# A delta-rule layer's triangular inverse: products moved to four quadrants of TensorE, evacuation split between ScalarE and VectorE

## The chip, the cores and the metric

One core of one Trainium2 chip runs the whole program. The metric is the device time of one execution in microseconds (us). The kernel before was timed in three runs, and one further execution was recorded by the hardware profiler.

## What is computed

A transformer layer on two sequences of 1,024 tokens with 256 features, all in fp32: a LayerNorm, a gated delta-rule attention (16 key heads, 32 value heads of width 128), a residual, and then a mixture of 64 experts. The change lies in the attention alone. There the sequence is cut into chunks of 64 tokens, and for each chunk and each value head a 64 x 64 lower-triangular system is inverted:

```python
A = -(einsum('bhnid,bhnjd->bhnij', k_beta, kc) * decay) * strict   # 64 x 64
Tm = solve_triangular(eye - A, eye, lower=True, unit_diagonal=True)
u = einsum('bhnij,bhnjv->bhniv', Tm, v_beta)
...
v_new = u_i - kcd_i @ S ;  out_i = q_i*exp(g_i) @ S + attn @ v_new ;  S = S*exp(g_last) + k_i^T @ v_new   # chunk after chunk
```

Since A is strictly triangular, the inverse is the product (1 + A)(1 + A^2)(1 + A^4)(1 + A^8)(1 + A^16)(1 + A^32). It takes repeated squaring: six rounds, one after the other.

## The kernel before, in words

`delta_rule` (line 332) does the attention. It goes over 16 pairs of value heads that share a key head, and for each pair over 8 blocks of 128 tokens, so 128 blocks. A block has two steps (two chunks of 64 tokens), two batches and two heads, so eight 64 x 64 inverses. Head u=0 lies on partitions 0 to 63 and u=1 on partitions 64 to 127 of every tile.

Each engine runs its own instruction list in order, and the lists are written out by hand (the four functions called `body`, lines 664, 808, 954 and 1106). Between engines there are semaphores: an instruction that must wait holds up everything behind it on its engine. In one pass of the body, block n is finished, the inverse of block m = n + 1 is computed, and the projection and the convolution of block n + 2 are begun. The inverse's rounds stand among the other work so that something lies between two rounds.

TensorE's order in a pass (lines 668 to 707): `gram`, `keys_state`, `turn`, `project` K, `values`, `turn_u` (turns L into its transpose U), `project` Q, round 1 (`first_round`), `core`, `turn`, round 2 (`next_round`), `grow`, `project` V, round 3, `keys_state`, `project` V+1, round 4, `values`, `turn_core`, `project` Z, round 5, `core`, `grow`, `project` Z+1, `project_out`, `sum_squares`, `turn_core`, round 6, `project_out`. Each fp32 product shows as two matmul records, each with its own weight load.

A round holds, for each of the eight inverses, L and its transpose U (both squared in each round) and the running product PROD. In the rounds 2 to 4 one product of width 128 gives L^T [U | PROD] into bank 4 (line 569), and another of width 64 squares L into bank 5 (line 546). Round 1 has two products of width 64 (lines 554 and 546), round 5 has two (572 and 546) and round 6 one (572). Head 0 uses rows and columns 0 to 63 of the array and head 1 rows and columns 64 to 127: two quadrants in turn.

ScalarE (lines 810 to 832) copies U (line 767) and L (line 768) out of the two banks after each round (`take_ul`). VectorE adds the new product to the old one (`take_p`, line 898). GpSimd makes the first product, 1 + U (`first_product`, line 1067). A round waits for ScalarE's copies and for the running product of the round before it, but never for the product that the round just ended has made: the sum `take_p(m, 2)` must be there for round 3.

VectorE's order in a pass (lines 956 to 977): `make_r`, `make_l` (makes L, line 886), `take_p` 2, `convolve` 0, `update`, `take_p` 3, `make_r`, `convolve` 1, `take_p` 4, `silu`, `gate`, `convolve` 2, `take_p` 5, `convolve` 3, `update`, `add_y`, `take_ssq`, `gate`, `take_p` 6, `silu`, `silu_z`, `add_y`. Each `convolve` is three instructions of line 847 and waits for one tap of ScalarE (line 725).

ScalarE's order: `token_major`, `take_u`, `take_values`, `take_ul` 1, `core_squares` (line 778, waits for TensorE's `core`), `take_raw` 0 (a copy at line 721, then two taps at line 725), `take_ul` 2, `token_major`, `core_scaled`, `take_ul` 3, `tanh_conv`, `take_ul` 4, `take_raw` 1, `take_values`, `take_ul` 5, and the rest.

Of the kernel before, what the change touches and what calls it, by code (L numbers as in the profile page):

```python
# [12 lines left out]
P = 128  # L13
# [318 lines left out]
def delta_rule(nc, io, k, pairs):  # L332
# [7 lines left out]
    with ExitStack() as ctx:  # L340
        def sb(name, shape, dt=F32):
            return ctx.enter_context(nc.sbuf_tensor(name, shape, dt))

        bank = [ctx.enter_context(nc.psum_tensor(f"bank{i}", [P, 512], F32)) for i in range(8)]
# [25 lines left out]
        rounds = sb("rounds", [P, 2, 2 * B, 3, C])  # L370
        L_, U_, PROD = 0, 1, 2
# [24 lines left out]
            projected_kq projected_v projected_z ssq_summed grammed turned u_turned squared powered  # L396
# [3 lines left out]
            hist_done kq_squared rn_ready diffed dec_args qg_ready cols_ready q_steps p1_ready  # L400
            s_decayed f_steps f_ready u_copied""")
# [82 lines left out]
        def _(pe):  # L484
# [49 lines left out]

            def turn_u(m):
                before, this = in_register(pe, 5 * m + 1), in_register(pe, m + 1)
                ready()
                pe.wait_ge(s["ul_out"], before)
                pe.wait_ge(s["p_out"], before)
                pe.wait_ge(s["l_ready"], this)  # L540
                tiles(2 * B, lambda i, h: te.matmul(bank[4][h, i * P:i * P + C], rounds[h, 0, i, L_], k.ident[h, h],
                                                    start=True, stop=True)).then_inc(s["u_turned"], 1)

            def square_l(w):

                return tiles(2 * B, lambda j, h: te.matmul(bank[5][h, j * C:(j + 1) * C], rounds[h, w, j, U_], rounds[h, w, j, L_],  # L546
                                                           start=True, stop=True))

            def first_round(m):

                this = in_register(pe, m + 1)
                ready()
                pe.wait_ge(s["u_out"], this)
                tiles(2 * B, lambda j, h: te.matmul(bank[4][h, j * P:j * P + C], rounds[h, 0, j, L_], rounds[h, 0, j, U_],
                                                    start=True, stop=True))
                square_l(0).then_inc(s["squared"], 1)

            def next_round(m, i):


                w = (i - 1) % 2
                this, before, powers = (in_register(pe, x) for x in (m + 1, 5 * m + i, 5 * m + i - 1))
                ready()
                pe.wait_ge(s["ul_out"], before)
                if i == 2:
                    pe.wait_ge(s["p1_ready"], this)
                pe.wait_ge(s["p_out"], powers)
                if i < 5:
                    mm = tiles(2 * B, lambda j, h: te.matmul(bank[4][h, j * P:(j + 1) * P], rounds[h, w, j, L_], rounds[h, w, j, U_:],  # L569
                                                             start=True, stop=True))  # L570
                else:
                    mm = tiles(2 * B, lambda j, h: te.matmul(bank[4][h, j * P + C:(j + 1) * P], rounds[h, w, j, L_],
                                                             rounds[h, w, j, PROD], start=True, stop=True))
                mm.then_inc(s["powered"], 1)
                if i < 6:
                    square_l(w).then_inc(s["squared"], 1)
# [8 lines left out]
            def values(st, n, slot):  # L585
                this, powers, cores = in_register(pe, st + 1), in_register(pe, 5 * n + 6), in_register(pe, st + 1)
# [67 lines left out]
            first_round(0)  # L654
# [5 lines left out]
            for i in range(2, 7):  # L660
                next_round(0, i)
            sum_squares(1)

            def body(pair, rr, n, odd, crossing, last):
# [15 lines left out]
                first_round(m)  # L680
# [3 lines left out]
                next_round(m, 2)  # L684
# [4 lines left out]
                next_round(m, 3)  # L689
                keys_state(st + 1, slot + 1)  # L690
                project(rr2, V_ + 1, 1, 1, "projected_v")
                next_round(m, 4)
# [6 lines left out]
                next_round(m, 5)  # L699
# [6 lines left out]
                next_round(m, 6)  # L706
# [6 lines left out]
        def _(act):  # L713
# [44 lines left out]
            def take_u(m):  # L758
                act.wait_ge(s["u_turned"], m + 1)
                a.copy(rounds[:, 0, :, U_], bank[4][:].rearrange("p (b x) -> p b x", b=2 * B)[:, :, 0:C]).then_inc(s["u_out"], 1)  # L760

            def take_ul(m, i):
                act.wait_ge(s["squared"], 5 * m + i)
                if i == 2:
                    act.wait_ge(s["p1_ready"], m + 1)
                if i < 5:
                    a.copy(rounds[:, i % 2, :, U_], bank[4][:].rearrange("p (b x) -> p b x", b=2 * B)[:, :, 0:C]).then_inc(s["u_copied"], 1)  # L767
                mm = a.copy(rounds[:, i % 2, :, L_], bank[5][:, 0:2 * B * C].rearrange("p (b x) -> p b x", b=2 * B))  # L768
# [29 lines left out]
            take_ul(0, 1)  # L798
            token_major(0, 0, 1)
            take_raw(1, 1)  # L800
            for i in range(2, 6):
                take_ul(0, i)
# [5 lines left out]
            def body(pair, rr, n, odd, crossing, last):  # L808
# [4 lines left out]
                take_ul(m, 1)  # L813
# [4 lines left out]
                take_ul(m, 2)  # L818
                token_major(m, q, 1)
                core_scaled(st)  # L820
                take_ul(m, 3)
                tanh_conv(n + 2, 0)
                take_ul(m, 4)
                take_raw(n + 2, 1)
                take_values(st + 1)
                take_ul(m, 5)
# [11 lines left out]
        def _(dve):  # L838
# [40 lines left out]
            def make_l(m, q):  # L879
# [3 lines left out]
                for p in range(2):  # L883
                    for b in range(B):
                        i = p * B + b
                        mm = v.scalar_tensor_tensor(out=rounds[:, 0, i, L_], in0=bank[3][:, i * P:i * P + C], scalar=l_scale[:, p, b:b + 1],
# [6 lines left out]
            def take_p(m, i, q):  # L893
                dve.wait_ge(s["powered"], 5 * m + i - 1)
                if i < 5:
                    dve.wait_ge(s["u_copied"], 4 * m + i)
                out = inv[:, 2 * q:2 * q + 2].rearrange("p s b x -> p (s b) x") if i == 6 else rounds[:, i % 2, :, PROD]
                v.tensor_tensor(out, bank[4][:].rearrange("p (b x) -> p b x", b=2 * B)[:, :, C:], rounds[:, (i - 1) % 2, :, PROD],  # L898
                                ALU.add).then_inc(s["p_out"], 1)
# [37 lines left out]
            v.memset(credits[:, 5:6], 0.0).then_inc(s["p_out"], 1)  # L937
# [7 lines left out]
            make_l(0, 0)  # L945
            for t in range(4):
                convolve(1, t)
            for i in range(2, 7):
                take_p(0, i, 0)
# [4 lines left out]
            def body(pair, rr, n, odd, crossing, last):  # L954
# [28 lines left out]
        def _(pool):  # L983
# [80 lines left out]
            def first_product(m):  # L1064
                pool.wait_ge(s["p_out"], 5 * m + 1)
                pool.wait_ge(s["u_out"], m + 1)
                mm = g.tensor_tensor(rounds[:, 1, :, PROD], rounds[:, 0, :, U_], k.ident_half[:].unsqueeze(1).broadcast_to([P, 2 * B, C]), ALU.add)
                mm.then_inc(s["p1_ready"], 1)

# [645 lines left out]
```

## Time and profile before

| | us |
|---|---|
| median of three runs (lowest to highest) | 3919.32 (3917.12 to 3922.36) |
| the profiled execution, its own time | 3914.27 |
| its span, first to last instruction | 3912.5 |
| granted TensorE clock, mean over the span | 0.938 of full |

The span is what the trace shows; some 2 us of the execution's time lie around it. TensorE is named PE in the rows, its weight loads PEld; VectorE is DVE, ScalarE ACT and GpSimd POOL. A row of the timeline gives the start of a merged group of instructions, its length, engine, line, operation, the tiles (out<-in), the shape and the count; in brackets the idle time of the engine before it and what ended that.

### The profile page before, as it was taken

What the parts mean: (1) busy time and instruction counts of PE and PEld (TensorE: products, weight loads), DVE (VectorE), ACT (ScalarE), POOL (GpSimd) and SP (SyncE); (2) the same over time, 40 slices, a digit from 0 to 9 for tenths busy, and PEclk for the clock granted to TensorE, in tenths of its full rate; (3) what the DMA queues carried; (4) which work ended last, traced back from release to release, by engine and by line L of the source; (5) the groups of instructions that cost most, each with busy time, mean ns of one, the idle gap of its engine ahead of it and who ended that gap; (6) DMA issues with size and microseconds to landing.
All of it is one profiled execution on the core that took longest, in us unless ns stands there. A gap on an engine that the chain in (4) does not pass through costs nothing. (4 is left out here: it accounts for less than half of the span.)

```text
span 3912.5 us, 130075 instructions
## 1 busy us (share of the span) xinstructions
PE 3557.6 (91%) x47040; PEld 2834.0 (72%) x47040; DVE 2157.9 (55%) x5571; ACT 1862.6 (48%) x5771; POOL 1857.3 (47%) x4112
## 2 busy tenths in 40 slices
PE   2799999999999999999999999999999999956671
PEld 2687878787787878787878787877878787843560
DVE  2455655565555655565556555655556555667114
ACT  2455555555555555555555555555555555551000
POOL 1354445444454445444544454444544454440673
PEclk8899999999999999999999999999999999977555
DMA  9101010101010001011010101010100000001555
GB/s 117 37 16 25 16 29 17 27 14 25 20 25 16 25 21 22 19 22 24 16 25 17 29 17 28 13 25 20 25 16 25 21 22 21 20 19 27 129 132 113
DMA packets 113998, 124.76 MB, mean 32 GB/s; under 512 B 17140, under 2 KB 105684, under 8 KB 113236
## 3 DMA queue, kind: packets, MB, share of 16 engines
q1 hardware_dynamic: 107608, 113.78, 13.3%
q0 software_dynamic: 6144, 7.09, 1.2%
q8 instruction: 230, 3.77, 0.4%
q14 instruction: 16, 0.13, 0.0%
HBM read 103.00 MB, written 17.01 MB: 31 GB/s over the span
## 5 line engine op out<-in xcount | busy, mean ns | idle before, releaser
L898 DVE TENSOR_TENSOR rounds<-bank,rounds 128x256 f32<-128x256 f32 x516 | 218.2, 423 | 1064.2 <-ACT rounds L767 1063.3
L847 DVE SCALAR_TENSOR_TENSOR conv<-raw,conv_w,conv 128x256 f32<-128x256 f32 x1560 | 751.2, 482 | 47.2 <-ACT conv L725 10.1
L491 PE MATMUL bank<-xT,w_proj 128*128 (+1 forms) x2080 | 585.6, 405 | 45.3 <-DMA w_proj<-in_w_proj 45.3
L1080 POOL TENSOR_TENSOR core_ms<-core_ss,q_scale 128x2 f32<-128x2 f32 x256 | 50.4, 197 | 914.2 <-ACT squares L778 914.0
L491 PEld LDWEIGHTS bank<-xT,w_proj 128*128 128x128 f32 x2080 | 361.9, 194 | 121.1 <-issue 67.5
L1074 POOL TENSOR_TENSOR state_d<-state,s_dec 128x512 f32<-128x512 f32 x256 | 266.6, 1041 | 364.8 <-DVE state L918 350.8
L569 PE MATMUL bank<-rounds 64*64 64x128 f32 x6192 | 422.1, 275 | 4.2 <-DVE rounds L898 4.2
L569 PEld LDWEIGHTS bank<-rounds 64*64 64x64 f32 x6192 | 328.6, 132 | 111.2 <-issue 111.2
L546 PE MATMUL bank<-rounds 64*64 64x64 f32 x10320 | 407.3, 218 | 0.0
L752 ACT ACTIVATE vb<-bank,v_scale 128x128 f32<-128x128 f32 x516 | 163.7, 373 | 457.5 <-PE bank L522 453.5
L546 PEld LDWEIGHTS bank<-rounds 64*64 64x64 f32 x10320 | 373.8, 135 | 0.0
L767 ACT COPY rounds<-bank 128x256 f32<-128x256 f32 x516 | 189.9, 368 | 326.2 <-PE bank L546 322.6
L1022 POOL TENSOR_TENSOR rn<-ssq,pow_half 128x8 f32<-128x8 f32 x130 | 212.9, 1638 | 190.2 <-DVE ssq L876 190.2
L729 ACT ACTIVATE th<-conv 128x512 f32<-128x512 f32 x260 | 163.5, 629 | 282.9 <-DVE conv L847 282.9
L784 ACT ACTIVATE core_n<-bank,core_f 128x128 f32<-128x128 f32 x512 | 165.3, 387 | 256.0 <-POOL core_f L1088 256.0
L632 PE MATMUL bank<-w_out,gated 128*128 128x256 f32 x1024 | 272.4, 388 | 7.3
L491 PE MATMUL bank<-xT,w_z 128*128 (+1 forms) x1032 | 278.3, 392 | 0.0
L768 ACT COPY rounds<-bank 128x256 f32<-128x256 f32 x645 | 242.7, 376 | 25.3 <-PE bank L546 16.8
L725 ACT ACTIVATE conv<-raw,conv_w 128x256 f32<-128x256 f32 x520 | 236.1, 501 | 8.4
L905 DVE SCALAR_TENSOR_TENSOR r<-bank,ks_scale,vb 128x128 f32<-128x128 f32 x512 | 154.9, 344 | 151.1 <-PE bank L582 151.1
L1086 POOL TENSOR_TENSOR core_rs<-core_var,pow_half 128x2 f32<-128x2 f32 x256 | 212.4, 830 | 21.3
L1060 POOL TENSOR_TENSOR qg<-kkq,e_blk 128x128 f32<-128x128 f32 x516 | 219.1, 456 | 0.0
(280 smaller groups left out, 7190.7 us busy)
## 6 DMA issues: line engine op xcount, KB each, us to landing
e_blk<-e_rows SPq DMA_DIRECT2D x260, 128.0 KB, 3.9
g_blk<-g_rows SPq DMA_DIRECT2D x262, 64.0 KB, 3.0
w_gate_up<-in_w_gate_up SPq DMA_DIRECT2D x64, 192.0 KB, 2.9
w_proj<-in_w_proj SPq DMA_DIRECT2D x17, 512.0 KB, 4.0
table<-zeros_wide SPq DMA_DIRECT2D x32, 262.0 KB, 9.5
part<-table SPq DMA_DIRECT2D x32, 256.0 KB, 10.4
w_down<-in_w_down SPq DMA_DIRECT2D x16, 384.0 KB, 5.2
w_z<-in_w_proj SPq DMA_DIRECT2D x17, 256.0 KB, 3.0
```

Of the source, the lines that this page charges most:

```text
L491: mm = te.matmul(bank[bk][:, place * 2 * BLK:(place + 1) * 2 * BLK], w, k.xT[:, kt, bass.ds(rr * 2, 2)].rearrange("p c b i -> p b c i"), s ...
L546: return tiles(2 * B, lambda j, h: te.matmul(bank[5][h, j * C:(j + 1) * C], rounds[h, w, j, U_], rounds[h, w, j, L_], start=True, stop=True))
L569: mm = tiles(2 * B, lambda j, h: te.matmul(bank[4][h, j * P:(j + 1) * P], rounds[h, w, j, L_], rounds[h, w, j, U_:], start=True, stop=True))
L632: mm = te.matmul(bank[2][:, 0:H], gated[:, u].rearrange("p b i -> p (b i)"), w_out[:, u], start=(u == 0), stop=(u == 1))
L725: a.activation(conv[:, t], raw[:, t, :, 0:BLK], ACT.Copy, scale=conv_w[:, t, 0:1]).then_inc(s["tap_in"], 1)
L768: mm = a.copy(rounds[:, i % 2, :, L_], bank[5][:, 0:2 * B * C].rearrange("p (b x) -> p b x", b=2 * B))
L847: v.scalar_tensor_tensor(out=conv[:, t], in0=raw[:, t, :, w:w + BLK], scalar=conv_w[:, t, w:w + 1], in1=conv[:, t], op0=ALU.mult, op1=ALU. ...
L898: v.tensor_tensor(out, bank[4][:].rearrange("p (b x) -> p b x", b=2 * B)[:, :, C:], rounds[:, (i - 1) % 2, :, PROD], ALU.add).then_inc(s[" ...
L1022: g.tensor_tensor(rn[:].rearrange("p k s b -> p (k s b)"), ssq[:].rearrange("p k s b -> p (k s b)"), k.pow_half[:], ALU.pow).then_inc(s["r ...
L1060: mm = g.tensor_tensor(qg[:, 2 * q + p, b], twice(kkq[:, q, b, p, 2]), e_blk[:, :, b, p * C:(p + 1) * C], ALU.mult)
L1074: g.tensor_tensor(f(state_d), f(state), s_dec[:, slot].rearrange("p b u -> p (b u)").unsqueeze(2).broadcast_to([P, 2 * B, D]), ALU.mult).t ...
L1086: g.tensor_tensor(core_rs[:], core_var[:], k.pow_half[:, 0:B], ALU.pow).then_inc(s["f_steps"], 1)
```

## The change

The products of a round go to four quadrants of the array. A head's data sit in one half of the rows, and its output goes to either half of the columns, so batch 0 and batch 1 trade halves from round to round. Batch 0 is collected in one bank and batch 1 in another (`pair_bank`), U, L and PROD side by side. A round's product is now (1 + L) times PROD, by itself, with a new tile `plus_one` that holds 1 + L; so a full round has three products of width 64 in place of one of width 128 and one of width 64. ScalarE copies bank 0 (128x384) and VectorE copies bank 1, and VectorE then makes 1 + L. GpSimd's first product goes.

```diff
-        L_, U_, PROD = 0, 1, 2
+        rounds = sb("rounds", [P, 2, B, 2, 3, C])
+        plus_one = sb("plus_one", [P, B, 2, C])
+        U_, L_, PROD = 0, 1, 2
...
+            def units(fn):
+                for p in range(2):
+                    for u, b in ((0, 0), (1, 1), (1, 0), (0, 1)):
+                        mm = fn(b, p, u)
+                return mm
...
-            def first_round(m):
...
-            def next_round(m, i):
+            def a_round(m, i):
...
+                if i == 1:
+                    pe.wait_ge(s["u_out"], this)
+                else:
+                    pe.wait_ge(s["ul_out"], before)
+                    pe.wait_ge(s["ul_half"], before)
+
+                def product(out, left, right):
+                    def one(b, p, u):
+                        h = (u + (i - 1) * b) % 2
+                        o = (h + b) % 2
+                        return te.matmul(rounds_out[u_half(o), b, p, out], left(b, p, u_half(h)), right(b, p, u_half(h)), start=True, stop=True)
+                    return units(one)
...
                 if i < 5:
+                    product(U_, at(L_), at(U_))
                 if i < 6:
+                    product(L_, at(U_), at(L_))
+                ready()
+                pe.wait_ge(s["one_added"], ones)
+                plus = lambda b, p, h: plus_one[h, b, p]
+                mm = product(PROD, plus, (lambda b, p, h: k.ident_half[h]) if i == 1 else at(PROD))
+                mm.then_inc(s["squared" if i < 6 else "inverted"], 1)
...
-            def take_ul(m, i):
+            def take_round(m, i):
                 act.wait_ge(s["squared"], 5 * m + i)
                 if i < 5:
+                    mm = a.copy(rounds[:, i % 2, 0].rearrange("p s w x -> p (s w x)"), pair_bank[:, 0, 0:6 * C])
+                else:
+                    mm = a.copy(rounds[:, i % 2, 0, :, L_:], rounds_out[:, 0, :, L_:])
                 mm.then_inc(s["ul_out"], 1)
...
-            def take_p(m, i, q):
+            def add_one(m, i):
+                if i == 0:
+                    dve.wait_ge(s["l_ready"], m + 1)
+                else:
+                    dve.wait_ge(s["squared"], 5 * m + i)
+                    if i < 5:
+                        mm = v.tensor_copy(rounds[:, i % 2, 1].rearrange("p s w x -> p (s w x)"), pair_bank[:, 1, 0:6 * C])
+                    else:
+                        mm = v.tensor_copy(rounds[:, i % 2, 1, :, L_:], rounds_out[:, 1, :, L_:])
+                    mm.then_inc(s["ul_half"], 1)
+                    dve.wait_ge(s["ul_half"], 5 * m + i)
+                    dve.wait_ge(s["ul_out"], 5 * m + i)
+                v.tensor_tensor(plus_one[:].rearrange("p b s x -> p (b s) x"), rounds[:, i % 2, :, :, L_].rearrange("p b s x -> p (b s) x"),
+                                k.ident_half[:].unsqueeze(1).broadcast_to([P, 2 * B, C]), ALU.add).then_inc(s["one_added"], 1)
+
+            def take_inverse(m, q):
+                dve.wait_ge(s["inverted"], m + 1)
+                v.tensor_copy(inv[:, 2 * q:2 * q + 2].rearrange("p s b x -> p b s x"), rounds_out[:, :, :, PROD]).then_inc(s["p_out"], 1)
...
                 make_l(m, q)
-                take_p(m, 2, q)
+                add_one(m, 0)
                 convolve(n + 2, 0)
+                add_one(m, 1)
                 update(st, False)
-                take_p(m, 3, q)
+                add_one(m, 2)
                 make_r(st + 1, slot + 1)
                 convolve(n + 2, 1)
-                take_p(m, 4, q)
+                add_one(m, 3)
                 silu(n + 2, 0, odd)
                 gate(st, odd, 0)
                 convolve(n + 2, 2)
-                take_p(m, 5, q)
+                add_one(m, 4)
                 convolve(n + 2, 3)
                 update(st + 1, last)
                 add_y(st, 2 * rr)
+                add_one(m, 5)
                 take_ssq(n + 2)
                 gate(st + 1, odd, 1)
-                take_p(m, 6, q)
+                take_inverse(m, q)
...
-            def first_product(m):
...
-                first_product(m)
```

The orders of TensorE and ScalarE keep their places (`a_round` stands where the old rounds stood, `take_round` where `take_ul` stood).

## Rows read from the trace of the kernel before

**Rows 1.** The page: span, and busy time, share and instructions of each engine.

```profile
span 3912.5 us, 130075 instructions
PE 3557.6 (91%) x47040; PEld 2834.0 (72%) x47040; DVE 2157.9 (55%) x5571; ACT 1862.6 (48%) x5771; POOL 1857.3 (47%) x4112
```

**Rows 2.** Waits of TensorE: who waited for whom, us in total, times, longest.

```profile
PE bank L513 <- issue: 47.1, 15, 3.4
...
PE bank L569 <- DVE rounds L898: 4.2, 2, 3.2
```

**Rows 3.** Timeline of TensorE, one block: start us, length us, engine, line, operation.

```profile
1499.80 0.94 PE L513 MATMUL bank<-kkq 128*128 128x128 f32 x7
...
1504.83 0.68 PE L554 MATMUL bank<-rounds 64*64 64x64 f32 x16
...
1505.90 0.66 PE L600 MATMUL bank<-state,qg 128*64 128x128 f32 x8
...
1507.66 1.09 PE L569 MATMUL bank<-rounds 64*64 64x128 f32 x16
...
1509.15 0.72 PE L615 MATMUL bank<-vt,kdec 64*128 64x128 f32 x8
...
1510.85 1.09 PE L569 MATMUL bank<-rounds 64*64 64x128 f32 x16
...
1512.34 0.66 PE L582 MATMUL bank<-state,kkq 128*64 128x128 f32 x8
...
1513.99 1.09 PE L569 MATMUL bank<-rounds 64*64 64x128 f32 x16
...
1515.38 0.60 PE L591 MATMUL bank<-r,inv 64*64 64x128 f32 x8
...
1517.14 0.68 PE L572 MATMUL bank<-rounds 64*64 64x64 f32 x16
...
1518.22 0.66 PE L600 MATMUL bank<-state,qg 128*64 128x128 f32 x8
...
1521.96 1.10 PE L504 MATMUL bank<-ones_col,sq 128*64 128x1 f32 x32
...
1523.36 0.68 PE L572 MATMUL bank<-rounds 64*64 64x64 f32 x16
1524.10 1.10 PE L632 MATMUL bank<-w_out,gated 128*128 128x256 f32 x4
1525.04 1.05 PE L513 MATMUL bank<-kkq 128*128 128x128 f32 x8
```

**Rows 4.** Timeline of ScalarE in the same block, from `core_squares` to the taps.

```profile
1507.19 0.28 ACT L778 ACTIVATE squares<-bank 128x128 f32<-128x128 f32 x1 [0.52 <-PE bank L605]
...
1507.71 0.59 ACT L721 COPY raw<-bank 128x512 f32<-128x512 f32 x1
1508.33 0.91 ACT L725 ACTIVATE conv<-raw,conv_w 128x256 f32<-128x256 f32 x2
```

**Rows 5.** Timeline of VectorE in the same block: the first sum of products.

```profile
1509.67 0.42 DVE L898 TENSOR_TENSOR rounds<-bank,rounds 128x256 f32<-128x256 f32 x1 [6.46 <-ACT rounds L767]
```

**Rows 6.** Groups by line: count, busy us, mean ns of one, idle before.

```profile
L847 DVE SCALAR_TENSOR_TENSOR conv<-raw,conv_w,conv 128x256 f32<-128x256 f32 x1560 | 751.2, 482 | 47.2 <-ACT conv L725 10.1
...
L905 DVE SCALAR_TENSOR_TENSOR r<-bank,ks_scale,vb 128x128 f32<-128x128 f32 x512 | 154.9, 344 | 151.1 <-PE bank L582 151.1
...
L870 DVE SCALAR_TENSOR_TENSOR zs<-thz,bank 128x512 f32<-128x512 f32 x129 | 87.7, 680 | 0.0
...
L1575 ACT COPY gatheredT<-moe_bank 128x384 f32<-128x384 f32 x16 | 7.7, 479 | 106.0 <-PE moe_bank L1540 106.0
```

**Rows 7.** A pair's start in the timeline, and stretches: busy by engine, PEclk, DMA.

```profile
1396.57 1.15 PE L513 MATMUL bank<-kkq 128*128 128x128 f32 x8 [3.17 <-issue]
...
1397.90:1401.30 3.40, 3.40 (x18) 2.24 (x14) 1.71 (x7) 1.14 (x4) 0.79 (x3) 0.50 0.15 40
...
139.90:146.50 6.60, 4.26 (x96) 3.91 (x96) 1.27 (x3) 1.42 (x5) 0.00 (x0) 1.00 0.01 2
```

More of the change, by code:

```diff
@@ L342, in sb @@
             return ctx.enter_context(nc.sbuf_tensor(name, shape, dt))
-        bank = [ctx.enter_context(nc.psum_tensor(f"bank{i}", [P, 512], F32)) for i in range(8)]
+        bank = [None if i in (4, 5) else ctx.enter_context(nc.psum_tensor(f"bank{i}", [P, 512], F32)) for i in range(8)]
+        pair_bank = ctx.enter_context(nc.psum_tensor("pair_bank", [P, 2, 512], F32))
+        rounds_out = pair_bank[:, :, 0:6 * C].rearrange("p b (s w x) -> p b s w x", s=2, w=3)
         w_proj = sb("w_proj", [P, KT, Z_, P])
@@ L533, in ready @@
                 pe.wait_ge(s["started"], 1)
-            def turn_u(m):
[L536 to L542, printed above, removed]
@@ L551, in first_round @@
                 this = in_register(pe, m + 1)
                 ready()
[L553 to L556, printed above, removed]
-            def next_round(m, i):
+                if not at_start(m):
+                    pe.wait_ge(s["p_out"], in_register(pe, m))
@@ L561, in next_round @@
+                pe.wait_ge(s["l_ready"], this)
+                for b in range(B):
+                    for p in range(2):
+                        for u in range(2):
+                            h = u_half(u)
+                            mm = te.matmul(rounds_out[h, b, p, U_], rounds[h, 0, b, p, L_], k.ident[h, h], start=True, stop=True)
+                mm.then_inc(s["u_turned"], 1)
+            def a_round(m, i):
                 w = (i - 1) % 2
-                this, before, powers = (in_register(pe, x) for x in (m + 1, 5 * m + i, 5 * m + i - 1))
+                this, before, ones = (in_register(pe, x) for x in (m + 1, 5 * m + i - 1, 6 * m + i))
@@ L563, in next_round @@
                 ready()
[L564 to L567, printed above, removed]
-                if i < 5:
[L569 to L573, printed above, removed]
@@ new lines, in a_round @@
+                at = lambda what: lambda b, p, h: rounds[h, w, b, p, what]
+                if i < 5:
+                    product(U_, at(L_), at(U_))
+                if i < 6:
+                    product(L_, at(U_), at(L_))
[4 more added lines that the diff above has]
+                mm.then_inc(s["squared" if i < 6 else "inverted"], 1)
@@ L585, in values @@
             def values(st, n, slot):
-                this, powers, cores = in_register(pe, st + 1), in_register(pe, 5 * n + 6), in_register(pe, st + 1)
+                this, powers, cores = in_register(pe, st + 1), in_register(pe, n + 1), in_register(pe, st + 1)
                 ready()
@@ L759, in take_u @@
                 act.wait_ge(s["u_turned"], m + 1)
[L760 to L762 removed]
+                a.copy(rounds[:, 0, :, :, U_], rounds_out[:, :, :, U_]).then_inc(s["u_out"], 1)
+            def take_round(m, i):
                 act.wait_ge(s["squared"], 5 * m + i)
[L764 to L765 removed]
                 if i < 5:
[L767 to L768 removed]
+                    mm = a.copy(rounds[:, i % 2, 0].rearrange("p s w x -> p (s w x)"), pair_bank[:, 0, 0:6 * C])
+                else:
+                    mm = a.copy(rounds[:, i % 2, 0, :, L_:], rounds_out[:, 0, :, L_:])
                 mm.then_inc(s["ul_out"], 1)
@@ L885, in make_l @@
                         i = p * B + b
-                        mm = v.scalar_tensor_tensor(out=rounds[:, 0, i, L_], in0=bank[3][:, i * P:i * P + C], scalar=l_scale[:, p, b:b + 1],
+                        mm = v.scalar_tensor_tensor(out=rounds[:, 0, b, p, L_], in0=bank[3][:, i * P:i * P + C], scalar=l_scale[:, p, b:b + 1],
                                                     in1=dec[:, 0, p, b], op0=ALU.mult, op1=ALU.mult)
@@ L945, in _ @@
             make_l(0, 0)
+            add_one(0, 0)
             for t in range(4):
                 convolve(1, t)
-            for i in range(2, 7):
-                take_p(0, i, 0)
+            for i in range(1, 6):
+                add_one(0, i)
+            take_inverse(0, 0)
             silu(1, 0, 1)
@@ L1100, in _ @@
             history(1, False)
-            first_product(0)
             gate_differences(1)
```

54 lines of the change are left out of this document (18 added, 36 removed).

## The prediction

> **What bounds the kernel now.** I read the page first. TensorE is busy for 91% of the span and VectorE for 55% [rows 1]: the kernel looks like one bound by TensorE. The table of waits supports this: TensorE's waits for the inverse's data are nearly absent (4.2 us in two waits, at the start of the attention), and its repeated wait is at the start of a head pair, 47.1 us in 15 waits [rows 2]. Then I read one block in the timeline. Two `gram` groups are 1525.04 - 1499.80 = 25.24 us apart [rows 3], and 128 blocks of 25.24 us are 3231 us, most of the span. What the reader should see is that the rounds run without a wait only because other work lies between two of them, and because VectorE's part of a round is needed late. VectorE sat idle 6.46 us before the block's first sum [rows 5]. It had slack there, and the convolution stood behind that sum.
>
> **What the products give back.** The 32 records of width 64 in round 1 take 1505.90 - 1504.83 = 1.07 us on two quadrants, 33 ns each [rows 3]. No row shows four quadrants at work. I bound the price by 33 ns (no gain) and half of it (twice as many at once), and take the half, 16.7 ns, because the width of a product, and not its count, sets these rows: 16 records of width 128 already need 1.09 us [rows 3]. A full round then has three products for eight inverses, 48 records, 0.80 us. Against the rows, start of the round to start of the next group:
> - round 1: 1.07 to 0.80, saves 0.27;
> - rounds 2 and 3: 1509.15 - 1507.66 = 1.49 and 1512.34 - 1510.85 = 1.49, each to 0.80, saves 0.69 twice;
> - round 4: 1515.38 - 1513.99 = 1.39 to 0.80, saves 0.59;
> - round 5 (32 records): 1518.22 - 1517.14 = 1.08 to 0.54, saves 0.54;
> - round 6 (16 records): 1524.10 - 1523.36 = 0.74, saves 0.27.
>
> Together **3.05 us less work on TensorE in a block**. `turn_u` stays on two quadrants.
>
> Against that gain speaks the Trainium skill, page "TensorEngine Tiling (Array Packing)", section "Performance Considerations": a matmul has an overhead of about 60 cycles, so one should not take a tiling factor from a dimension that is already small. By it, as an estimate, 48 records at 25 ns would need 1.20 us, and a block would be about 2.0 us longer than in my sum. The rows here neither confirm nor deny it, since none goes below 33 ns.
>
> **What the copies cost.** ScalarE's copy of 128x384 has a row in another stage: 479 ns [rows 6]. VectorE's copy of 128x384 has none; it lies between 0.42 us for 128x256 [rows 5] and 0.68 us for 128x512 [rows 6], and I take the middle, 0.55. Making 1 + L is bounded by 0.42 [rows 5] above and by half of that below; I take 0.42. ScalarE loses four copies of U and GpSimd its first product. I cost both at a gain of nothing, since neither ended a wait.
>
> **What moves onto the path.** TensorE now starts round i + 1 only after VectorE has copied its bank of round i (`ul_half`). `add_one(m, i)` stands where `take_p(m, i + 1)` stood, but for the first: it stands *behind* `convolve(n + 2, 0)`. So VectorE's in-order work before each copy lies between two rounds. I walk one block in the times of the rows, with 0.05 us for each signal, an estimate from the close starts in the rows.
>
> Round 2. Round 1 is 0.27 shorter, so `core` and ScalarE's squares begin 0.27 earlier, at 1506.92, and the taps at 1508.06 [rows 4]. The first tap is done after half of 0.91, at 1508.52. The convolution is three instructions of 482 ns [rows 6], 1.45 us: 1508.57 to 1510.02. The copy ends at 1510.57 and round 2 starts at 1510.62. TensorE is there at 1507.66 - 0.27 = 1507.39 [rows 3]. **Wait 3.23.**
>
> Round 3. Round 2 ends at 1511.42; `grow` needs 0.72 [rows 3], and then `update`, two additions of 0.42, ends at 1513.03. The copy ends at 1513.58, round 3 starts at 1513.63. TensorE's work between (1510.85 - 1509.15 = 1.70) ends at 1513.12. **Wait 0.51.**
>
> Round 4. Round 3 ends at 1514.43; `keys_state` 0.66 [rows 3], `make_r` two of 344 ns [rows 6], the second convolution 1.45, the copy 0.55, signals: round 4 at 1517.88. TensorE's work between (1513.99 - 1512.34 = 1.65) ends at 1516.08. **Wait 1.80.**
>
> Round 5. Round 4 ends at 1518.68. The third convolution's tap stands on ScalarE behind its copy of round 4 (0.48), the raw copy (1508.33 - 1507.71 = 0.62) and the tap (0.46) [rows 4]: 1520.29. Convolution 1.45, copy 0.55: round 5 at 1522.39. TensorE's work between (1517.14 - 1515.38 = 1.76) ends at 1520.44. **Wait 1.95.**
>
> In round 5 the products wait for 1 + L: 0.42 plus a signal after the copy against 0.27 us of squares, 0.2. Between rounds 5 and 6 lie 1523.36 - 1518.22 = 5.14 us of TensorE's work [rows 3], which cover the fourth convolution and the next copy; that cover would fail only if VectorE were over 2 us late. For the last `project_out`, whose gate stands behind more of VectorE's work, I add 0.2.
>
> Waits 3.23 + 0.51 + 1.80 + 1.95 + 0.2 + 0.2 = 7.89; less 3.05 this is **4.84 us longer per block**, 30.1 us in place of 25.24. Times 128: 620 us.
>
> **The clock.** After a wait of 3.17 us at a pair's start the granted clock was 0.50, that is 1.2 GHz, in the stretch 1397.90 to 1401.30, which TensorE spent fully busy [rows 7]; 3.40 us there do 1.70 us of full-speed work, so one such stretch costs up to 1.70. After a similar wait, of 3.2 us [rows 2], the clock stayed at 1.00 with TensorE busy 4.26 of 6.60 us [rows 7]. The wait before round 2 is as long, in each block. Between nothing and 1.70 I take 1.2, since such a stretch would cover mostly work on the path. Times 128: 154 us.
>
> Sum: 3914.27 (the profiled execution, 5 us under the median) + 620 + 154 = 4688; on the scale of the median **4693, rounded to 4690**.
>
> **The rivals.**
> - *Two abreast.* The quadrants don't add up: records keep to 33 ns. For it speaks that the 32 one-column records of line 504 also need 1.10 us [rows 3], some 34 ns each, so there may be a floor per record; against it, these are weight loads of full height, which may have their own price. The four full rounds would take 1.60 us, 0.80 more each, round 5 0.54 more and round 6 0.27, less the 0.2 wait in round 5: 3.8 us a block, 486 us: 5022 with the clock full, 5176 with the low stretch. Chance 0.22.
> - *The clock stays full*, because activity before and after the wait suffices: 3914 + 620 + 5 = 4539. Chance 0.20.
> - *The clock falls twice or more in a block*, since rounds 4 and 5 also wait near 2 us: one more 1.2 us, about 4845. Chance 0.08.
> - *Faster.* The convolution is done before VectorE is needed. It decides at the first tap: if line 725 ended some 3.3 us earlier, before round 1 is over, VectorE would stand ready, and of the other waits little would remain. Then 128 x 3.05 = 390 us are gained: 3529. Against it: the tap comes behind `core_squares` in ScalarE's order, and `core` behind round 1 in TensorE's [rows 4], and the change moves neither. Chance 0.04, with 0.01 for a cancellation of gains and waits.
>
> **How the numbers follow.** My forecast has 0.45. The range 4500 to 5050 holds it, the full clock (4539, with 0.3 us a block for errors in the walk), the second low stretch and the lower edge of two abreast: about 0.80. The likeliest case alone is 4580 to 4800. Faster by over 0.2% (about what a measurement here can tell from no change): 0.04. Within: 0.01. Slower: 0.95.
>
> **What the profile would show.** Right: in the waits, TensorE waits about 3.2 us before round 2 in each block, released by VectorE's copy, and 1.5 to 2 us before rounds 4 and 5; the convolution of tile 0 starts right behind the tap; a full round of 48 records takes about 0.8 us; TensorE's busy share falls well under 91%. Two abreast: 1.6 us a round. Wrong altogether: round 2 starting right after `turn`, with VectorE's copy finished before it. The clock's part shows as stretches at 0.50 inside blocks, not at the pairs' starts alone.

## The result, and the profile after

Four runs of the changed kernel gave a median of **5126.63 us** (5120.19 to 5139.08), four of the kernel before beside them 3919.60 us. The ratio is 1.308, 95% interval 1.306 to 1.311: slower by 1207 us. Forecast were 4690 in a range of 4500 to 5050. The sign was right, and the time lies 77 us above the range.

The page of the profile (a run of 5139.08 us), for [rows 1]:

```profile
span 5137.3 us, 147231 instructions
PE 3759.1 (73%) x55296; PEld 2864.7 (56%) x55296; DVE 2681.1 (52%) x6473; ACT 1790.3 (35%) x5255; POOL 1747.0 (34%) x3982
PEclk7888888888888988888888888888888988887755
q8 instruction: 530, 8.68, 0.8%
```

No engine is busy for three quarters of the span any more; TensorE fell from 91% to 73%. The third line is the granted clock in 40 equal slices of the span, in tenths: it is below full nearly everywhere. The fourth is the queue that brings instructions, with 530 packets; before it had 230:

```profile
q8 instruction: 230, 3.77, 0.4%
```

TensorE's waits, for [rows 2] (us in total, times, longest):

```profile
PE pair_bank L576 <- DVE rounds L912: 882.8, 391, 4.8
PE bank L518 <- issue: 169.5, 46, 4.9
```

The first line is the wait that was forecast: rounds (all on line 576) that wait for VectorE's copy. The second is the start of a block, and number 1 below shows that 31 of its waits come with a jump of the loop: 47.1 us in 15 waits before, 169.5 in 46 now. One block on TensorE, for [rows 3]:

```profile
2040.58 1.05 PE L518 MATMUL bank<-kkq 128*128 128x128 f32 x8
...
2045.78 0.69 PE L576 MATMUL pair_bank<-rounds 64*64 64x64 f32 x32
2046.29 0.41 PE L576 MATMUL pair_bank<-ident_half,plus_one 64*64 64x64 f32 x16
2046.64 0.66 PE L612 MATMUL bank<-state,qg 128*64 128x128 f32 x8
...
2051.74 0.69 PE L576 MATMUL pair_bank<-rounds 64*64 64x64 f32 x32 [3.27 <-DVE rounds L912]
...
2053.24 1.90 PE L496 MATMUL bank<-xT,w_proj 128*128 x4
2055.08 1.14 PE L576 MATMUL pair_bank<-rounds 64*64 64x64 f32 x32
...
2060.16 1.07 PE L576 MATMUL pair_bank<-rounds 64*64 64x64 f32 x32 [1.75 <-DVE rounds L912]
...
2065.69 0.46 PE L576 MATMUL pair_bank<-rounds 64*64 64x64 f32 x16 [1.36 <-DVE rounds L912]
...
2073.35 1.05 PE L518 MATMUL bank<-kkq 128*128 128x128 f32 x8
```

The block takes 2073.35 - 2040.58 = 32.77 us. It is one of the shorter ones: from `gram` to `gram` the blocks of this trace take 35.5 us on average, jumps included, and those of before 25.9. Round 1 takes 2046.64 - 2045.78 = 0.86 us. Round 2 waits 3.27 us, round 4 1.75 and round 5 1.36. Round 3 waits for nothing, but the projection ahead of it takes 1.90 us and its own first 32 records 1.14, where round 1's took 0.69: TensorE runs there at the lower clock, as the stretches below show. VectorE beside it, for [rows 5]:

```profile
2049.60 1.52 DVE L859 SCALAR_TENSOR_TENSOR conv<-raw,conv_w,conv 128x256 f32<-128x256 f32 x3 [4.91 <-ACT conv L737]
2051.05 0.55 DVE L912 COPY rounds<-pair_bank 128x384 f32<-128x384 f32 x1
2051.63 0.42 DVE L918 TENSOR_TENSOR plus_one<-rounds,ident_half 128x256 f32<-128x256 f32 x1
...
2054.67 0.90 DVE L918 TENSOR_TENSOR plus_one<-rounds,ident_half 128x256 f32<-128x256 f32 x1
```

VectorE idles 4.91 us in front of the convolution, until ScalarE's tap, and copies round 1 only behind it, though round 1 had ended by 2046.29 + 0.41 = 2046.70. The last line is the same addition as the one above it at twice the time; GpSimd multiplies the state beside it (its own timeline):

```profile
2054.25 1.04 POOL L1095 TENSOR_TENSOR state_d<-state,s_dec 128x512 f32<-128x512 f32 x1 [3.98 <-DVE state L942]
```

Three stretches of this block, for [rows 7] (busy by engine, PEclk, DMA):

```profile
2047.80:2051.70 3.90, 0.67 (x6) 0.42 (x4) 1.99 (x5) 2.01 (x7) 1.71 (x5) 1.00 0.57 85
2053.45:2056.87 3.42, 3.42 (x56) 2.48 (x57) 2.09 (x4) 1.48 (x7) 1.04 (x1) 0.50 0.02 5
2060.30:2063.70 3.40, 3.40 (x60) 2.95 (x58) 1.72 (x6) 1.96 (x5) 0.00 (x0) 0.50 0.00 0
```

TensorE worked 0.67 of 3.90 us in the first stretch, and the clock still stood at 1.00. In the second, behind the wait, TensorE is fully busy at 0.50, which is 1.2 GHz; then the clock comes back, and behind round 4's wait it falls a second time. The trace has 265 such stretches in the 128 blocks, one to three in nearly every block. With the two levels 1.00 and 0.50, a mean clock c over a span s means s x 2(1 - c) at the low one: 5137.3 x 2 x 0.156 = 1603 us, against 3912.5 x 2 x 0.062 = 485 before, which lie mostly outside the attention.

### The profile page after: what moved, and what is told of

The parts are those of the page before. It is cut to its first block and busy times, and to the rows that moved or that the text cites. A ratio compares the mean times of both kernels' runs of the same rounds, so it can differ in the third digit from the quotient of the medians.

```text
span 5137.3 us, 147231 instructions
## 1 busy us (share of the span) xinstructions
PE 3759.1 (73%) x55296; PEld 2864.7 (56%) x55296; DVE 2681.1 (52%) x6473; ACT 1790.3 (35%) x5255; POOL 1747.0 (34%) x3982
## 5 line engine op out<-in xcount | busy, mean ns | idle before, releaser
L576 PE MATMUL pair_bank<-rounds 64*64 64x64 f32 x18576 | 500.4, 255 | 882.8 <-DVE rounds L912 882.8
L576 PEld LDWEIGHTS pair_bank<-rounds 64*64 64x64 f32 x18576 | 414.3, 161 | 1128.8 <-issue 1128.8
L778 ACT COPY rounds<-pair_bank 128x384 f32<-128x384 f32 x516 | 247.3, 479 | 985.8 <-PE pair_bank L576 985.8
L918 DVE TENSOR_TENSOR plus_one<-rounds,ident_half 128x256 f32<-128x256 f32 x774 | 397.3, 513 | 22.1
L942 DVE TENSOR_TENSOR state<-bank,state_d 128x256 f32<-128x256 f32 x480 | 181.3, 419 | 433.4 <-PE bank L627 433.4
L576 PE MATMUL pair_bank<-rounds,plus_one 64*64 64x64 f32 x10320 | 335.5, 249 | 17.2 <-DVE plus_one L918 4.0
L576 PEld LDWEIGHTS pair_bank<-rounds,plus_one 64*64 64x64 f32 x10320 | 274.2, 159 | 58.8 <-issue 45.3
L518 PE MATMUL bank<-kkq 128*128 128x128 f32 x1032 | 167.5, 314 | 169.5 <-issue 169.5
L912 DVE COPY rounds<-pair_bank 128x384 f32<-128x384 f32 x516 | 283.6, 550 | 3.9 <-PE pair_bank L576 3.9
L627 PE MATMUL bank<-vt,kdec 64*128 64x128 f32 x2048 | 252.0, 382 | 0.0
```

Of the source, the lines that this page charges most:

```text
L518: mm = te.matmul(bank[3][:, i * P:(i + 1) * P], kkq[:, q, b, p, 0:2].rearrange("p u i -> p (u i)"), kkq[:, q, b, p, 1:3], start=True, stop ...
L576: return te.matmul(rounds_out[u_half(o), b, p, out], left(b, p, u_half(h)), right(b, p, u_half(h)), start=True, stop=True)
L627: mm = te.matmul(bank[bk][:, b * D:(b + 1) * D], kdec[u_half(u), slot, b], vt[u_half(u), b], start=True, stop=True)
L778: mm = a.copy(rounds[:, i % 2, 0].rearrange("p s w x -> p (s w x)"), pair_bank[:, 0, 0:6 * C])
L912: mm = v.tensor_copy(rounds[:, i % 2, 1].rearrange("p s w x -> p (s w x)"), pair_bank[:, 1, 0:6 * C])
L918: v.tensor_tensor(plus_one[:].rearrange("p b s x -> p (b s) x"), rounds[:, i % 2, :, :, L_].rearrange("p b s x -> p (b s) x"), k.ident_hal ...
```

## The experiments

Theory A: the loss is three things that add up: the waits for VectorE's copy behind the convolutions, the low clock that follows these waits, and the loop's jump back. The rivals are named in each expectation. Numbers 1 to 4 start from the changed kernel.

**1. TensorE's list without the inner loop.** `per_pair` loops over two blocks at a time inside a pair; here TensorE alone gets the eight blocks of a pair written out.

```diff
-            per_pair(pe, body)
+            with pe.Fori(0, pairs) as pair:
+                for rr in range(NB):
+                    body(pair, rr, pair * NB + rr, rr % 2, rr >= NB - 2, rr == NB - 1)
```

> TensorE's list has all eight blocks of a head pair written out, so that it jumps back once in a pair and not three times; nothing else changes. Theory A (the waits at the first gram of a loop pass, 169.5 us in 46 waits against 47.1 in 15 before, come from the jump back: the longer list no longer stays at hand and is fetched anew): about 16 such waits and 45 to 60 us remain, and with them go the low clock stretches right behind; 4950 to 5010 us. Rival B (they come from the work itself, or straight code is not fetched in time either): 46 waits or others of the same sum, 5110 to 5140 us.

Measured: 4971.63 us (ratio 1.270, 1.265 to 1.275), 155 us less. Instruction packets 472.

```profile
PE bank L518 <- issue: 45.1, 15, 3.3
```

The 31 waits that had come on top are gone; the 15 at the pairs' starts are as before. The jump back of the inner loop is a cost of its own: 124 of the 155 us are the waits themselves.

**2. The copy ahead of the first convolution.**

```diff
                 add_one(m, 0)
-                convolve(n + 2, 0)
                 add_one(m, 1)
+                convolve(n + 2, 0)
```

> One change in VectorE's list: the copy of round 1 and 1 + L stand ahead of the first convolution. Theory (VectorE's order makes the wait before round 2): that wait goes from 3.27 to under 0.3 us; the convolution then stands before the copy of round 2, so that about 1 us of it comes back before round 3; 2.4 us a block by the walk, 300 us, and up to 218 more from the clock: 4600 to 4830 us. Rival (the whole wait only moves to round 3, since the convolution must be done in any case): 5050 to 5140 us.

Measured: 4687.97 us (ratio 1.198, 1.189 to 1.206). Rounds 2, 3 and 4 of a block:

```profile
2071.28 0.69 PE L576 MATMUL pair_bank<-rounds 64*64 64x64 f32 x32
...
2075.28 0.69 PE L576 MATMUL pair_bank<-rounds 64*64 64x64 f32 x32 [1.38 <-DVE rounds L912]
...
2080.24 0.69 PE L576 MATMUL pair_bank<-rounds 64*64 64x64 f32 x32 [1.74 <-DVE rounds L912]
```

The wait of round 2 is gone, and round 3 has one of 1.38 us instead: the convolution now stands between the copies of rounds 1 and 2. One moved line gave back 439 of 1207 us, part of it as clock (0.882 over the span, 0.844 before the move), and 48 as fewer waits at the loop's jumps: these fell to 121.3 us in 32, though TensorE's list is the same. Why is open.

**3. The wait of round 2 filled with idle work.** Seven products whose results nothing reads stand between `turn` and round 2.

```diff
                 turn(m, q, 1)
+                for x in range(7):
+                    te.matmul(bank[6][:, 256:512], w_proj[:, 0, 0], k.xT[:, 0, 0:2].rearrange("p c b i -> p (c b i)"), start=True, stop=True)
                 a_round(m, 2)
```

> Seven products of width 256 into an unused half of a bank, some 3 us of TensorE's work, stand before round 2's wait and fill it; their results are not used. Theory (the wait before round 2 lets the clock fall, and the low stretch costs time on the path): about one low stretch a block in place of two, 1.2 to 1.7 us a block less, 4900 to 4980 us. Rival (TensorE waits for VectorE anyway, so that the low clock costs nothing): within 20 us of 5127, or slower by what the filler delays.

Measured: 4994.07 us (ratio 1.276, 1.268 to 1.284), 133 us less than the changed kernel and 14 above what was expected. More work on TensorE made the kernel faster. The mean clock rose from 0.844 to 0.889, and the stretches at 0.50 in the blocks fell from 265 to 152; of the gain, 26 us are fewer waits at the loop's jumps (143.8 us in 47). The waits before rounds 4 and 5 stayed; number 5 fills them too.

**4. Two quadrants in place of four,** everything else as in the changed kernel.

```diff
-                        h = (u + (i - 1) * b) % 2
-                        o = (h + b) % 2
+                        h = u
+                        o = h
```

> Every product stays in the quadrant of its own half (no trading between batches), all else as in the changed kernel: banks, copies, order. Theory (four quadrants do work at once in the changed kernel): a full round goes from 0.86 to about 1.6 us, and the time rises by 3 to 3.8 us a block, less what a busier TensorE gets back from the clock: 5350 to 5600 us. Rival (records are limited one by one, wherever they run): rounds and time as before, 5127 within 20 us.

Measured: 5454.02 us (ratio 1.393, 1.388 to 1.398). Round 1 and the group behind it:

```profile
2065.35 1.15 PE L576 MATMUL pair_bank<-rounds 64*64 64x64 f32 x32
...
2066.90 0.66 PE L612 MATMUL bank<-state,qg 128*64 128x128 f32 x8
```

2066.90 - 2065.35 = 1.55 us in place of 0.86: the four quadrants do work abreast, and the rival "two abreast" of the prediction falls.

**5. All waits filled.** This completes number 3: number 1, with idle products ahead of the rounds 2, 4 and 5.

```diff
                 turn(m, q, 1)
+                for x in range(7):
+                    te.matmul(bank[6][:, 256:512], k.ident[:], k.xT[:, 0, 0:2].rearrange("p c b i -> p (c b i)"), start=True, stop=True)
                 a_round(m, 2)
...
+                pe.wait_ge(s["raw_in"], 2 * n + 5)
+                for x in range(3):
+                    te.matmul(bank[0][:, 256:512], k.ident[:], k.xT[:, 0, 0:2].rearrange("p c b i -> p (c b i)"), start=True, stop=True)
                 a_round(m, 4)
...
+                for x in range(4):
+                    te.matmul(bank[0][:, 256:512], k.ident[:], k.xT[:, 0, 0:2].rearrange("p c b i -> p (c b i)"), start=True, stop=True)
                 a_round(m, 5)
```

> The written-out list of TensorE, with filler products (results not used) in the waits before rounds 2, 4 and 5: 3.0, 1.3 and 1.7 us of them. VectorE's and ScalarE's orders are those of the changed kernel, so its waits for the copies are still there, only filled. Theory (the walk of one block was right in its waits, and what it missed beside the jump back is the low clock on the path): the low stretches inside blocks nearly go, and the time comes to the walk's own sum without the clock's term, 4539 us, or up to 120 above for what the fillers delay: 4540 to 4660 us. Rival (the low clock mostly overlaps waits; the walk missed other work): 4800 to 4970 us.

Measured: 4679.87 us (ratio 1.196, 1.190 to 1.201), 292 less than number 1 and 20 above what was expected. The span and clock of number 1, then of this one, then TensorE's timeline of a block of this one:

```profile
core 0: 4963.2 us, clock 0.845
```

```profile
core 0: 4681.1 us, clock 0.947
```

```profile
2037.04 1.05 PE L518 MATMUL bank<-kkq 128*128 128x128 f32 x8
...
2048.20 0.69 PE L576 MATMUL pair_bank<-rounds 64*64 64x64 f32 x32 [0.26 <-DVE rounds L921]
...
2051.24 0.69 PE L576 MATMUL pair_bank<-rounds 64*64 64x64 f32 x32 [0.41 <-DVE rounds L921]
2052.17 0.46 PE L576 MATMUL pair_bank<-rounds,plus_one 64*64 64x64 f32 x16 [0.24 <-DVE plus_one L927]
2052.56 0.66 PE L594 MATMUL bank<-state,kkq 128*64 128x128 f32 x8
...
2056.02 0.69 PE L576 MATMUL pair_bank<-rounds 64*64 64x64 f32 x32 [0.45 <-DVE rounds L921]
...
2060.69 0.50 PE L576 MATMUL pair_bank<-rounds 64*64 64x64 f32 x16 [0.30 <-DVE rounds L921]
...
2068.36 1.05 PE L518 MATMUL bank<-kkq 128*128 128x128 f32 x8
```

Each filled round of this block still waits a little for the copy, so the idle work delays none of them, and the granted clock is 1.00 over the whole block; 12 stretches at 0.50 are left in the 128 blocks (245 in number 1). This is the block that the prediction walked: the waits without their clock. It takes 2068.36 - 2037.04 = 31.32 us.

**6. A longer list in the kernel before.** 33 products of one column, unread, ahead of round 2 in the kernel before, so that a block has 887 instructions of TensorE, weight loads and its sequencer's included, as the changed kernel has, and not 755. The outer and inner loops are those of before.

```diff
                 turn(m, q, 1)
+                for x in range(33):
+                    te.matmul(bank[6][u_half(x % 2), 511:512], k.ident[:, 0:C], k.ones_col[:], start=True, stop=True)
                 next_round(m, 2)
```

> The kernel before with 33 products of one column in TensorE's list ahead of round 2 in each block, so that a block has as many of TensorE's records as in the changed kernel (887 against 755); their results are not used. They cost some 1.9 us a block by themselves. Theory A (the jump back costs a fetch once the loop's list is long enough): about 46 waits at the first gram of a pass, 130 to 170 us, in place of 15 and 47. Rival B (those waits come from the changed kernel's own waits): 15 waits and 47 us as before.

Measured, one run: 4344.70 us.

```profile
PE bank L513 <- issue: 141.0, 47, 3.5
```

15 waits became 47, 3.0 us each, with no four quadrants and no copies on VectorE. So a longer list is enough to bring them. Its length alone does not say how many: number 2 had the changed kernel's list and 32. (Of the 432 us of longer time these waits are 94; TensorE's busy time, 3894.2 us for 3557.6, has the 337 of the 33 products.)

**7. The copies ahead of the convolutions, everywhere.** Number 1, with VectorE's half copy and the addition apart, both as early as the round allows, where `add_one` did them together (its lines go). On ScalarE `core_squares`, `core_scaled` and `tanh_conv` each move behind a copy of a round, and `take_raw` 1 ahead of the copy of round 4.

```diff
                 make_l(m, q)
                 plus(m, 0)
+                take_half(m, 1)
+                plus(m, 1)
                 convolve(n + 2, 0)
+                take_half(m, 2)
+                plus(m, 2)
                 update(st, False)
+                take_half(m, 3)
+                plus(m, 3)
                 make_r(st + 1, slot + 1)
                 convolve(n + 2, 1)
+                take_half(m, 4)
+                plus(m, 4)
...
                 convolve(n + 2, 2)
+                take_half(m, 5)
+                plus(m, 5)
                 convolve(n + 2, 3)
```

> The changed kernel with TensorE's list written out for a pair, and the orders of VectorE and ScalarE changed: each copy of a half bank and each 1 + L ahead of the convolution that stood before it, the raw copies and their taps ahead of the squares. Theory (nothing but the orders and the jump back takes the gain away): the waits before rounds 2 to 5 nearly go, the clock stays full, and the 3 us a block of the four quadrants come out, less what VectorE's longer work costs: about 1.9 us a block under the kernel before, 3600 to 3800 us. Rival (VectorE's extra copies are too much wherever they stand, or the clock falls anyway): 3920 us or more.

Measured: 3798.90 us (ratio 0.969, 0.965 to 0.974). Of the waits for the copies 7.1 us in 4 are left, and the kernel is faster than the one before. Its longest new wait, 102.9 us in 128, was for VectorE's `y_sum`.

**8. A step further.** In VectorE's order the addition of round 3 stands behind `make_r`, the first `gate` behind the copy of round 5, the addition of round 5 behind `convolve` 3 and `add_y`, the second `update` behind the second `gate`, and the second `add_y` ahead of the last `silu`. On ScalarE `core_squares` stands behind `token_major`, the copy of round 5 behind the second `core_squares`, and `decays` ahead of the last tanh. (`take_raw` 1, which the expectation names, had moved in number 7 already.)

> As the run with both orders changed, but 1 + L is put behind other work of VectorE, so that it doesn't wait for its own copy and for ScalarE's, and more of ScalarE's list is moved (the second raw copy ahead of round 4, the decays ahead of the tanh). Theory: 0.8 us a block less again, 3500 to 3700 us. Rival: these waits are covered by other work, within 20 us of the other.

Measured: **3730.30 us** (ratio 0.952, 0.950 to 0.955), 30 above what was expected, and the fastest of all. Its page and the first four rounds of a block:

```profile
PE 3293.0 (88%) x55296; PEld 2510.3 (67%) x55296; DVE 2694.8 (72%) x6473; ACT 1775.1 (48%) x5255; POOL 1874.4 (50%) x3982
```

```profile
2039.83 1.05 PE L518 MATMUL bank<-kkq 128*128 128x128 f32 x8
...
2047.86 0.69 PE L576 MATMUL pair_bank<-rounds 64*64 64x64 f32 x32
...
2050.42 0.69 PE L576 MATMUL pair_bank<-rounds 64*64 64x64 f32 x32
...
2052.93 0.69 PE L576 MATMUL pair_bank<-rounds 64*64 64x64 f32 x32
2054.03 0.46 PE L576 MATMUL pair_bank<-rounds,plus_one 64*64 64x64 f32 x16 [0.40 <-DVE plus_one L921]
...
2063.67 1.05 PE L518 MATMUL bank<-kkq 128*128 128x128 f32 x8
```

A block takes 2063.67 - 2039.83 = 23.84 us, and TensorE bounds it again, at 88% with less work than before (3293 us, 3558 in [rows 1]).

**9. The same order on two quadrants,** with the edit of number 4.

> The order of the last but two kernels (the one that ran in 3730.3 us), with each head kept in its own half of the columns, so that a round's products run on two quadrants. The question is how much of that kernel's gain the four quadrants carry. Theory (in this order TensorE sets the time, so each us less of its rounds counts): a full round goes from 0.86 to 1.55 us, 0.69 more in four rounds, about 0.46 more in round 5 and 0.23 in round 6, 3.45 us a block; less the waits that this closes (46.9 us in all for 1 + L, 0.37 us a block): 3.1 us a block, 395 us, 4050 to 4180. Rival (the new order alone carries the gain, and VectorE, ScalarE or GpSimd set the time, so that TensorE has slack): 3730 to 3850, no slower than the kernel before.

Measured: 4024.08 us (ratio 1.029, 1.024 to 1.034), 26 below what was expected. So in one and the same order four quadrants are worth 4024 - 3730 = 294 us, 2.3 us a block. The expectation reckoned with 3.45 us of TensorE's time; of the difference, 0.64 us a block are waits that number 8 has and number 9 has not (46.9 us for 1 + L, 35.5 for the gate, against 1.1 and none), and the rest is not traced. Without the quadrants, the new order does not beat the kernel before. The products of the kernel before in the new order were not run.

**10. GpSimd held back.** Number 8, and GpSimd's multiplication of the state waits for an addition of VectorE.

```diff
                 rms_factor(st, slot)
+                pool.wait_ge(s["one_added"], 6 * m + 5)
                 decay_state(st + 1, n, slot + 1)
```

> The reordered kernel (3730.3 us, ratio 0.9524) with one wait more: GpSimd multiplies the state by its decay only after VectorE has made the 1 + L of round 5. In the traces so far VectorE's addition for 1 + L takes 0.42 us when GpSimd does nothing beside it, and 0.90 (changed kernel) or 1.18 us on average (reordered kernel) for the one of round 4 or 3 that starts while this multiplication of GpSimd runs; TensorE then waits 0.40 us, 46.9 us in all. Theory (the two engines hold each other up): the addition falls to 0.42 us in every block, the waits for 1 + L go, and 30 to 50 us are won: 3680 to 3702. Part of it may come back, since the multiplication then meets VectorE's silu. Rival (the addition of that round is slow for its own data or its place, not for GpSimd): it stays at about 1.2 us, and the time stays at 3715 to 3750.

Measured: 3811.14 us (ratio 0.974, 0.972 to 0.976). In number 8, and then here, VectorE's addition after round 3, GpSimd's multiplication and the first `silu` (`kkq`), here with TensorE's wait for the gate behind it:

```profile
2052.56 1.04 POOL L1108 TENSOR_TENSOR state_d<-state,s_dec 128x512 f32<-128x512 f32 x1
...
2052.61 1.27 DVE L921 TENSOR_TENSOR plus_one<-rounds,ident_half 128x256 f32<-128x256 f32 x1
...
2056.16 1.09 DVE L872 SCALAR_TENSOR_TENSOR kkq<-th,conv 128x256 f32<-128x256 f32 x3
```

```profile
2046.46 0.41 DVE L921 TENSOR_TENSOR plus_one<-rounds,ident_half 128x256 f32<-128x256 f32 x1
...
2049.44 1.94 DVE L872 SCALAR_TENSOR_TENSOR kkq<-th,conv 128x256 f32<-128x256 f32 x3
...
2049.61 1.15 POOL L1108 TENSOR_TENSOR state_d<-state,s_dec 128x512 f32<-128x512 f32 x1 [4.05 <-DVE plus_one L921]
...
2053.69 1.10 PE L644 MATMUL bank<-w_out,gated 128*128 128x256 f32 x4 [0.76 <-DVE gated L956]
```

And of TensorE's waits here:

```profile
PE bank L644 <- DVE gated L956: 142.3, 242, 0.9
```

The mechanism held: the addition takes 0.41 us once the multiplication is elsewhere, and the waits for it fell from 46.9 to 1.1 us. The forecast of the time failed: the multiplication now lengthens the `silu`, from 1.09 to 1.94 us, the gate comes late, and TensorE's wait for the gate rises from 35.5 to 142.3 us. The stall was moved to a worse place, not removed. (The two waits make 61 of the 81 us that were lost; the rest is not traced.)

## Why the prediction was right or wrong

**What held.** The mechanism and its place: VectorE's copy behind the convolution, in each block. In the block shown round 2 waited 3.27 us (3.23 forecast), round 4 1.75 (1.80) and round 5 1.36 (1.95; TensorE came late to it at the low clock), and VectorE's copy took 0.55 us, the middle that was taken. Round 3's wait of 0.51 is hidden in the changed kernel by TensorE's slowness and shows as 0.41 in number 5. The give-back was nearly right: a full round took 0.86 us on four quadrants, not 0.80. The 32 records of its squares take 2046.29 - 2045.78 = 0.51 us, 16 ns each, which is the half of 33 ns that was taken. The rule that spoke against it, in the Trainium skill's page "TensorEngine Tiling (Array Packing)", section "Performance Considerations" (an overhead of about 60 cycles for each matmul), isn't borne out here: by it, as an estimate, the 32 records would have needed 0.80 us, and they took 0.51.

**Where it failed.** The sum was short in three terms. Each is measured as a difference of two medians: the walk 4679.87 - 3912.70 = 767 us (number 5 and the kernel before beside it), the clock 4971.63 - 4679.87 = 292 (numbers 1 and 5), the jump 5126.63 - 4971.63 = 155 (with the low clock behind it). Together 1214, against 1207 measured; the medians of the kernel before beside these runs differ by up to 7 us. The forecast was 620, 154 and nothing.

- *The clock, 138 us short.* The step "one such stretch" counted a stretch behind round 2 alone. There are two in a block on average: in the block shown the second came behind round 4's wait of 1.75 us. Together they cost 292 us, 2.28 in each of 128 blocks, or 1.14 for each of two, where 1.2 was taken for one. That 1.2 was a choice between nothing and 1.70, so the closeness is in part luck; and the two aren't alike, since filling round 2's wait alone gave back 133 - 26 = 107 us, 0.84 a block (number 3). The rival "The clock falls twice or more in a block" described this and got a chance of 0.08. Its two waits near 2 us stood in the walk, and the trace of before had a row that spoke for it. The wait of 3.2 us with the clock at 1.00 behind it, which the prediction leans on [rows 7], is followed by a shorter one, and behind that TensorE is fully busy at 0.50:

```profile
149.70 1.10 PE L504 MATMUL bank<-ones_col,sq 128*64 128x1 f32 x32 [2.18 <-ACT sq L735]
```

```profile
152.10:155.40 3.30, 3.30 (x16) 2.22 (x12) 1.24 (x6) 0.69 (x3) 2.80 (x11) 0.50 0.00 0
```

- *The loop's jump, 155 us short.* The sum had no term for it. The change makes TensorE's list longer, 55296 records where there were 47040 [rows 1], and [rows 2] showed a wait of 3.1 us at a pair's start that nothing in the profile explains ("issue"). I took it as given. By its place it goes with the outer loop's jump back in TensorE's list; in the longer list the inner loop's jump, free before, costs the same 3 us (numbers 1 and 6).
- *The walk, 147 us short.* 31.32 us in number 5 against 30.08 in the walk. From start to start the largest gap is round 3 to round 4, 2056.02 - 2051.24 = 4.78 us against 4.25. Round 3 itself took 2052.56 - 2051.24 = 1.32 us where 0.80 was forecast: its first 32 records were done after 0.69, and then it waited 0.24 us for 1 + L. "Making 1 + L is bounded by 0.42 [rows 5] above" is the step that failed: beside GpSimd's multiplication it took 0.90 us, and the walk gave round 3 no wait for it. The other gaps, from `gram` to round 6, are 0.03 to 0.33 us longer, in part because a full round takes 0.86 and not 0.80, and round 5 0.85 and not 0.54 with 0.2 of waiting; the rest is not traced.

The range ended at 5050. It would have held any two of the three misses, but not all three, and they all went the same way. Its upper end rested on the lower edge of the rival "two abreast", which number 4 refutes, and not on a reserve for terms left out. (By the prediction's own terms that edge is 4539 + 486 = 5025, not 5022; nothing hangs on it.)

## What to carry to other kernels

When a copy between two steps of a chain moves to another engine, look first at what stands ahead of it in that engine's order: here the same four quadrants cost 31% with the copy behind a convolution, and gained 4.8% with the copies first and TensorE's list written out. A wait on TensorE can have a price beside its own length, the low clock after it: count each wait that the walk finds as a candidate for one, not the longest alone. And ask of each list that a change makes longer whether its loop still jumps for free.

## What the runs showed of the hardware that was not expected

- Idle work on TensorE shortened the kernel by 292 us (numbers 1 and 5): the mean clock rose from 0.845 to 0.947, and in the block shown it stayed at 1.00 (2.4 GHz).
- A loop's jump that cost nothing with 755 instructions a block in TensorE's list cost 3.0 us with 887 (number 6: 141.0 us in 47 waits), and the list written out had no such wait within a pair (number 1). With the same 887 only 32 of these waits stood in number 2, so the length isn't all.
- VectorE's addition of two 128x256 tiles takes 0.42 us alone and 0.90 or 1.27 us beside a GpSimd multiplication that had started first (the changed kernel and number 8), and 0.41 once that multiplication is elsewhere (number 10). The Trainium skill's page "SBUF — State Buffer", section "Who interferes with whom", states that a VectorE instruction with two inputs in SBUF contends with a GpSimd instruction that reads SBUF; the trace agrees, and in the changed kernel GpSimd starts at 2054.25 and ends at 2055.29, and VectorE's addition, begun at 2054.67, ends at 2055.57, 0.28 us later.
